# Picking the third chunk's x by one-hot matmuls, and loading the fourth's alone

**Profile.** How to read it: one execution, slowest core, us unless ns; L and a number is a source line. 1 busy time by engine, 2 the same in 40 slices (tenths; PEclk the granted TensorE clock), 3 DMA queues, 4 the chain that set the end, 5 groups by cost and what they waited for, 6 DMA issues and landing times.

```text
span 440.9 us, 2955 instructions
## 1 busy us (share of the span) xinstructions
PE 421.9 (96%) x1034; PEld 193.6 (44%) x1034; DVE 298.3 (68%) x280; ACT 34.9 (8%) x61; POOL 251.6 (57%) x203
## 2 busy tenths in 40 slices
PE   8799993699999999999999999999999999999997
PEld 3456441344444444444444444444444444444444
DVE  1245760788787787878787877778778787788310
ACT  1025000000000000000000000000000000000212
POOL 5777887888888887858884888588805000000000
PEclk9999998699999999999999999999999999999999
DMA  7400154350744282347314750575056504031000
GB/s 247 124 5 7 18 94 114 139 108 14 215 131 85 38 284 55 47 113 218 81 19 91 244 97 13 106 239 107 7 103 234 98 2 86 12 65 30 1 0 2
DMA packets 25010, 40.72 MB, mean 92 GB/s; under 512 B 6971, under 2 KB 11969, under 8 KB 24866
## 3 DMA queue, kind: packets, MB, share of 16 engines
q10 hardware_dynamic: 10320, 17.72, 19.8%
q0 software_dynamic: 10224, 19.69, 15.8%
q1 hardware_dynamic: 4450, 3.11, 2.5%
HBM read 23.65 MB, written 1.12 MB: 56 GB/s over the span
## 4 chain that ended last, share of the span: by engine, by line
PE 81%; POOL 11%; issue 3%; DMA 3%; DVE 0%; SPq 0%; ACT 0%; DVEq 0%; POOLq 0%
PE acc L294 57%; PE acc L282 20%; POOL e L237 11%; PE acc L315 2%; PE h_ps L305 2%; DMA x<-x_pair,index_sb 1%; DMA e<-table,rows_sb 1%; DMA starts_sb<-table_starts 1%; PE acc L324 0%; DMA x_pair<-e 0%; POOL x L248 0%; DVE prod L476 0%; SPq L214 0%; SPq L219 0%; POOL rows_sb L255 0%
## 5 line engine op out<-in xcount | busy, mean ns | idle before, releaser
L294 PE MATMUL acc<-prod,w_sb 128*128 128x512 f32 x640 | 277.9, 592 | 0.0
L495 DVE TENSOR_TENSOR prod<-x,h 128x1024 f32<-128x1024 f32 x160 | 194.3, 1224 | 61.1 <-PE acc L294 29.8
L237 POOL DMA_INDIRECT e<-table,rows_sb x162 | 206.4, 1274 | 49.3 <-issue 48.8
L294 PEld LDWEIGHTS acc<-prod,w_sb 128*128 128x128 f32 x640 | 121.6, 190 | 152.7 <-issue 152.7
L282 PE MATMUL acc<-prod,w_sum 128*128 128x512 f32 x224 | 100.9, 603 | 11.4 <-DVE prod L476 11.4
L476 DVE TENSOR_TENSOR prod<-x 128x1024 f32<-128x1024 f32 x48 | 58.6, 1226 | 44.4 <-PE acc L294 16.5
L282 PEld LDWEIGHTS acc<-prod,w_sum 128*128 128x128 f32 x224 | 43.2, 194 | 66.2 <-issue 66.2
L248 POOL DMA_INDIRECT x<-x_pair,index_sb x35 | 44.2, 1264 | 34.2 <-DVE prod L495 16.1
L407 ACT ACTIVATE h_direct<-acc 128x512 f32<-128x512 f32 x16 | 9.6, 597 | 177.7 <-PE acc L282 177.7
L426 ACT ACTIVATE cur<-acc 128x512 f32<-128x512 f32 x16 | 9.6, 597 | 172.7 <-PE acc L294 172.7
L508 DVE TENSOR_REDUCE zin_b<-cur 128x32 f32<-128x512 f32 x16 | 10.9, 679 | 14.6 <-ACT cur L426 14.6
(11 more groups left out here) (26 smaller groups left out, 43.1 us busy)
## 6 DMA issues: line engine op xcount, KB each, us to landing
h<-h_direct ACTq DMA_DIRECT2D x60, 256.0 KB, 5.9
e<-table,rows_sb POOLq DMA_INDIRECT x162, 3.2
w_sb<-w SPq DMA_DIRECT2D x1, 1280.0 KB, 11.5
x_pair<-e SPq DMA_DIRECT2D x42, 24.4 KB
x<-x_pair,index_sb POOLq DMA_INDIRECT x35, 5.6
wt_sb<-wt ACTq DMA_DIRECT2D x1, 512.0 KB, 9.6
w_ij<-w0a ACTq DMA_DIRECT2D x1, 448.0 KB, 4.0
w_ji<-w0b ACTq DMA_DIRECT2D x1, 448.0 KB, 7.6
```

What stands on the lines that cost most here:

```text
L237: pool.indirect_dma_start(out=e[:, c % ES, k * D:(k + 1) * D], out_offset=None, in_=table, in_offset=bass.IndirectOffsetOnAxis(ap=rows_sb[ ...
L294: ins = nc.tensor.matmul(acc1[c % 2][:, :], w1_sb[:, t, :], prod[:, u % RING, n, :], start=(t == 0), stop=(t == TILES1 - 1))
L495: nc.vector.tensor_tensor(prod[:, u % RING, :, :], x_at(c)[:, a, :].unsqueeze(1).broadcast_to([P, 2, NC]), h[:, c % 2, 2 * q:2 * q + 2, :] ...
```

**Starting point.**

| | before |
|---|---|
| median of 3 runs | 443.27 us (441.71 to 444.27) |
| the profiled execution's own time | 442.7 us |
| span of its profile | 440.9 us |
| TensorE matmul busy | 421.9 us (96%) |
| VectorE busy | 298.3 us (68%) |
| GpSimd busy | 251.6 us (57%) |
| ScalarE busy | 34.9 us (8%) |

**Task.**

```python
e = jnp.stack([tbl_0[ids[:, 0]], ..., tbl_38[ids[:, 38]]], axis=1)      # 512 x 39 x 16
z0 = jnp.einsum('bid,bjd->bdij', x0, x0).reshape(B, D, F0 * F0)          # x0 = e
cur0 = jax.nn.relu(jnp.einsum('bdk,kl->bld', z0, W0))                    # W0: 39*39 x 128
next_h, direct0 = jnp.split(cur0, 2, axis=1)
z1 = jnp.einsum('bid,bjd->bdij', x0, next_h).reshape(B, D, F0 * Fk)      # Fk = 64
cur1 = jax.nn.relu(jnp.einsum('bdk,kl->bld', z1, W1))                    # W1: 39*64 x 128
z = jnp.sum(jnp.concatenate([direct0, cur1], axis=1), axis=-1)
h = jnp.concatenate([z, dense_ctx], axis=1)
h = jnp.maximum(h @ W_top1 + b_top1, 0.0)
h = jnp.maximum(h @ W_top2 + b_top2, 0.0)
y = h @ W_top3
```

**Patch.** Chunk 2 (the third) is picked on TensorE as chunks 0 and 1 are: 11 gathers in place of 10, 15 one-hot matmuls ahead of layer 1 of chunk 1, five copies by ScalarE. Chunk 3 then has no partner and is loaded alone (`load_one`) from a DRAM tensor of half the width. From chunk 4 on pairs are loaded as before. ScalarE takes the sums of chunk 0's layer 1 out of PSUM and then chunk 2's x. The products of zeros at the start are 18 in place of 15.

```diff
--- before.py
+++ after.py
@@ -25,7 +25,7 @@
 
 PARTS = 3
 GATHERS = 10
-PICKED = 2
+PICKED = 3
 PICK_GATHERS = 11
 IDS = PICKED * PICK_GATHERS + (CH - PICKED) * GATHERS
 TAIL_P = PARTS * F
@@ -64,7 +64,7 @@
 L0_AT = 3
 AHEAD = 4
 ES = 3
-WARM_UP = 15
+WARM_UP = 18
 RING = 4
 XS = 2
 PC = 2 * NC
@@ -109,8 +109,9 @@
         b2_sb = sb("b2_sb", [P, M2])
 
         e = sb("e", [P, ES, PICK_GATHERS * D])
-        x_pair = [None] + [nc.dram_tensor(f"x_pair{m}", [FR, PC], F32, kind="Internal").ap()
-                           for m in range(1, CH // 2)]
+        x_one = nc.dram_tensor("x_one", [FR, NC], F32, kind="Internal").ap()
+        x_pair = [None, None] + [nc.dram_tensor(f"x_pair{m}", [FR, PC], F32, kind="Internal").ap()
+                           for m in range(2, CH // 2)]
         x = sb("x", [P, XS, POS, PC])
         h_direct = sb("h_direct", [P, 2, NC])
         h = sb("h", [P, 2, HB, NC])
@@ -129,7 +130,7 @@
         y_ps = acc1[CH % 2]
         warm_ps = acc1[0]
         h0_ps = h1_ps
-        x_ps = [h1_ps + [acc1[1]], [acc1[1], acc0[1]] + h1_ps[:3]]
+        x_ps = [h1_ps + [acc1[1]], [acc1[1], acc0[1]] + h1_ps[:3], h1_ps[3:] + h1_ps[:3] + h1_ps[3:]]
 
         ids_in = sem("ids_in")
         index_in = sem("index_in")
@@ -183,10 +184,10 @@
 
 
         def gathered_of(c):
-            return 16 * (GATHERS * (c // ES + 1) + (1 if c % ES < PICKED else 0))
+            return 16 * (GATHERS * (c // ES + 1) + 1)
 
         def stored_of(c):
-            return X_STORED * (c // ES + (0 if c % ES < PICKED else 1))
+            return X_STORED * (c // ES)
 
         def loaded_of(m):
             return 16 * (m // XS + m % XS)
@@ -208,7 +209,7 @@
             sp.dma_start(w1_sb[:, :, :], w1).then_inc(w1_in, 16)
             for c in range(PICKED, CH):
                 sp.wait_ge(gathered[c % ES], gathered_of(c))
-                rows = x_pair[c // 2][:, c % 2 * NC:(c % 2 + 1) * NC]
+                rows = x_pair[c // 2][:, c % 2 * NC:(c % 2 + 1) * NC] if c > PICKED else x_one
                 for r in range(PARTS):
                     first = r * GATHERS * D
                     sp.dma_start(rows[0:F, first:first + GATHERS * D],
@@ -239,11 +240,18 @@
                         in_offset=bass.IndirectOffsetOnAxis(ap=rows_sb[:, at_k:at_k + 1], axis=0),
                     ).then_inc(gathered[c % ES], 16)
 
+            def load_one(c):
+                pool.wait_ge(x_stored[c % ES], stored_of(c))
+                for a in range(POS):
+                    pool.indirect_dma_start(
+                        out=x_at(c)[:, a, :], out_offset=None, in_=x_one[0:F, :],
+                        in_offset=bass.IndirectOffsetOnAxis(ap=index_sb[:, a:a + 1], axis=0),
+                    ).then_inc(x_in[c // 2][a], 16)
+
             def load_pair(m):
                 for c in (2 * m, 2 * m + 1):
                     pool.wait_ge(x_stored[c % ES], stored_of(c))
-                if m >= XS:
-                    pool.wait_ge(prod_ready, unit1(2 * (m - XS) + 1, U1 - 1) + 1)
+                pool.wait_ge(prod_ready, unit1(2 * (m - XS) + 1, U1 - 1) + 1)
                 for a in range(POS):
                     pool.indirect_dma_start(
                         out=x[:, m % XS, a, :], out_offset=None, in_=x_pair[m][0:F, :],
@@ -258,11 +266,15 @@
                 if n == 0:
                     gather(0, 0, PICK_GATHERS)
             gather(1, 0, PICK_GATHERS)
-            gather(2, 0, GATHERS)
+            gather(2, 0, PICK_GATHERS)
             gather(3, 0, GATHERS)
             gather(4, 0, AHEAD)
             pool.wait_ge(index_in, 16)
-            for m in range(1, CH // 2):
+            load_one(PICKED)
+            gather(4, AHEAD, GATHERS)
+            gather(5, 0, GATHERS)
+            gather(6, 0, AHEAD)
+            for m in range(2, CH // 2):
                 load_pair(m)
                 for c in (2 * m + 2, 2 * m + 3):
                     if c < CH:
@@ -330,6 +342,10 @@
                 for a in range(POS):
                     if c == 1 and a >= 2:
                         pe.wait_ge(h0_ready, a - 1)
+                    if c == 2 and a >= 1:
+                        pe.wait_ge(x_ready[1], POS)
+                    if c == 2 and a == POS - 1:
+                        pe.wait_ge(x_ready[2], 1)
                     for r in range(PARTS):
                         first = r * PICK_GATHERS * D
                         width = min(PICK_GATHERS * D, NC - first)
@@ -353,6 +369,8 @@
             pick(1)
             pe.wait_ge(w1_in, 16)
             for c in range(CH):
+                if c == 1:
+                    pick(2)
                 for k in range(U1):
                     if k == L0_AT and c == 0:
                         pe.wait_ge(x_ready[1], POS)
@@ -450,6 +468,10 @@
             for c in range(CH):
                 if c + 1 < CH:
                     take_h(c + 1)
+                    if c == 0:
+                        take_cur1(0)
+                        take_x(2)
+                        continue
                 else:
                     act.wait_ge(mlp_in, MLP_IN)
                     mlp(0)
@@ -466,7 +488,7 @@
                 for a in ((0, 1, 2), (3,), (), (REST,))[k]:
                     if c < PICKED:
                         dve.wait_ge(x_ready[c], a + 1)
-                    elif c % 2 == 0:
+                    elif c % 2 == 0 or c == PICKED:
                         dve.wait_ge(x_in[c // 2 % XS][a], loaded_of(c // 2))
                 u = unit0(c, k)
                 room(u)
```

**Effect.** Change in run time: -0.41%.

| | before | after |
|---|---|---|
| median of 20 runs each | 443.02 us (441.18 to 444.81) | 441.27 us (440.13 to 442.83) |
| ratio after / before | | 0.9959, 95% interval 0.9946 to 0.9972 |
| the profiled execution's own time | 442.7 us | 440.13 us |
| span of its profile | 440.9 us | 438.2 us |
| TensorE matmul busy | 421.9 us | 427.3 us |

The account below looks back on a forecast made before the run. TensorE's stream sets the end, but GpSimd's load holds the fifth chunk to about 124 us, 5.1 us ahead of 129.14, with perhaps half a microsecond of lower clock behind the new wait: 438.5 us, range 434.5 to 441.3.

Parts of the forecast that it names:

- The old wait ends and the pick is paid for it: TensorE at the third chunk: 13.0 us of wait and slow records go, a pick of about 4.6 us is added.
- GpSimd holds the fifth chunk: GpSimd's load of the fifth chunk's x moves to about 113.5 us; TensorE starts at about 124, not 120.7.
- The price of the clock: Behind the new wait of some 3 us at the next pair, lower clock costs perhaps half a microsecond.
- The products of zeros: Three more at the start fit into the 2.74 us wait for the first gathers, bringing 1 us or so at most.
- Later pairs have room: Pairs after that of the fifth chunk: claimed to have room; no size given.
- The strongest way to no gain: Fifth chunk's tiles land 11 us after issue, as the old pair's fourth, and the clock falls again: about 444 us.
- The rival, by which the pick's 4.5 us on TensorE ate the gain: Early-load experiment's rival: the pick, not the load, ate the gain; time within 1 us of 441.3; no chance given.

**Why the prediction was right in its mechanism and wrong in its size.**

The main cause of the measured outcome: the change removed a wait of 10.89 us for the third chunk's x, but a wait of 5.16 us came in its place at the fifth chunk, because the load of the fifth and sixth chunk's x goes out only when the sixth chunk's rows are gathered and stored (at 114.87 us), and TensorE's clock fell to half in it again. With eight of the sixth chunk's gathers left out, so that this load came early, the kernel took 433.42 us in place of 441.27; with TensorE merely kept busy through the wait it took 438.78. TensorE's own stream won 10.0 us (13.0 for the old wait and its slow records, less 4.35 for the pick, which is the one-hot matmuls that make the third chunk's x, and 1.4 from an earlier start); in the trace 5.2 of them went into the new wait and 2.2 into the lower clock behind it, and 2.7 were left. Forecast was 438.5 us, a gain of 4.8 us; the medians differ by 1.75.

Point by point:

- **The old wait ends and the pick is paid for it: right.** The prediction had 13.0 us won (the wait and the slow records behind it) and 4.6 us for the pick. The trace has no wait at the third chunk, and the pick moves what follows by 4.35 us (63.09 to 67.44).
- **GpSimd holds the fifth chunk: right, its start in part by luck.** It forecast a start at about 124 us; the trace has 124.26, against 129.14 before. On the way two errors cancel. The load was forecast from 113.5 us on, by the number of issues ahead of it, and came at 114.87: the list was done at about 112.9, and the last thing waited for was the sixth chunk's store. With four of the listed gathers put behind the load, GpSimd stood 9.13 us and the load still went out at 114.84. The forecast's pitch of 1.73 us between the tiles was too long in turn: VectorE had no product to make, and they went out 1.25 us apart.
- **The price of the clock: wrong, and this is the step that failed.** The prediction put "perhaps half a microsecond" on the lower clock behind a new wait of about 3 us, a figure for which it named no row; its one measured price, 2.11 us behind the 10.89 us wait, is four times that. The wait itself was 5.16 us, as TensorE arrived at it at 119.1 us and not at 120.7. The trace has 14 records in 8.38 us where 6.17 is usual, 2.21 us, about as much as those 2.11. The price did not follow the wait's length: behind waits of 5.2 to 10.9 us it was 2.1 to 2.3 us in four traces and 1.5 in a fifth (6.02 us of wait, 7.67 for the records). It is about half of the time from the start of the work until the granted clock is back, 4.1 to 4.5 us in the four and 2.9 in the fifth. Whether a wait of 3 us would have been charged stays open: one of 2.76 us (with the pick's price doubled) cost 0.1 us, one of 2.74 us at the start of the kernel before cost 1.7 us. With products of zeros in the wait these records took 6.25 us, and the kernel 2.5 us less. The Trainium skill, page "TensorE: Matmul & The Clock Gate", section "Part 1: The HAM clock gate", says that the throttled clock is the default and that activity releases it; the trace agrees: the granted clock fell to 0.50 while TensorE stood and came back 4.3 us after the work had begun. With 2.2 us in place of 0.5 the forecast of 438.5 becomes 440.2. The profiled execution took 440.13, but the forecast was of the median, 441.27, so this term explains 1.7 of the 2.8 us that were missed.
- **The products of zeros: mis-sized, with little effect on the end.** The prediction gave the three more of them at the start 1 us at most. TensorE's stream came 1.4 us earlier by them (the 40 records of the first chunk's layer 1 start at 51.08 against 52.48), since the first pick no longer waits 2.74 us and runs at full clock. In the trace of after that lengthened the new wait, whose end the load sets. With the 15 products of before the changed kernel took 441.83 us, 0.56 us more, with overlapping intervals; in that run's trace the load was 1.3 us later too, so that their share of the gain is not settled.
- **Later pairs have room: right.** No other wait for x holds TensorE in the trace of after.
- **The strongest way to no gain** (the tiles land 11 us after their issue, and the clock falls): its first half did not come, as the third tile landed in 5.3 us; its second half did.
- **What is left:** the median of 20 is 441.27, 1.1 us above the profiled execution, which was the fastest. In two other traces the fifth chunk started at 125.09 (with the gathers put behind the load) and 126.45 (with 15 products of zeros), as its tiles landed later or were issued later. Of the six traces in which TensorE waits at this pair, that of after has the fastest landing of the third tile (5.3 us; the others 5.4 to 6.2). That the ordinary execution of the changed kernel loses its microsecond there is likely, but no trace of one shows it.

The rival, by which the pick's 4.5 us on TensorE ate the gain, does not hold as the main cause: with two thirds of the pick left out the fifth chunk started at 124.21 us in place of 124.26, and the wait grew by what the pick had shrunk. A part of that time seems to reach the end: 1.2 of 2.5 us taken away, and 1.8 of 4.3 us added, in medians whose intervals overlap with the changed kernel's. With the time added, the sixth chunk's stores took longer (3.92 us in place of 1.58 for their second part) and the load went out 1.5 us later. TensorE's progress sets when ScalarE sends out the four transfers that spread h over its tile, and these lie differently against the sixth chunk's gather and stores in each trace: from the last gather to the load passed at most 8.3 us in the kernel before (transfers of h from 112.8 us, behind the stores), 9.4 with most of the pick left out (from 100.1), 10.1 in the changed kernel (from 102.6) and 12.2 with the time added (from 106.8, beside the stores). That these transfers slow the stores fits this, but it was not tried by itself.

**What to carry to other kernels.**

When a wait on a producer's chain of transfers is removed, follow that chain to its next delivery before counting the gain: only what the next delivery allows is won, here 4.9 of about 10 us. Ask which event of that chain comes last (here the last gather's landing and store, not the count of issues), and price a wait of TensorE as its length plus a restart: behind waits of 5.2 to 10.9 us the next records cost 1.5 to 2.3 us more. When the wait can't be removed, unneeded products in it can give the restart back, 2.5 us here.

**What the runs showed of the hardware that I had not expected.**

- The clock fell at different times of standing: about 2.6 us after TensorE's last record in the changed kernel (119.1 to 121.7), about 4.7 us after it in the kernel before (69.8 to 74.5). A wait of 2.76 us left it at 1.00 all through (in the run with the doubled pick, 14 records in 6.25 us), while behind a wait of 2.74 us at the start of the kernel before the first pick took 5.39 us in place of 3.71, with a granted clock of 0.50 from 20 to 23 us. Here are TensorE's stretches in the kernel before, around its long wait:

```profile
74.00:74.50 0.50, 0.00 (x0) 1.00 0.96 385
74.50:75.00 0.50, 0.00 (x0) 0.54 0.68 164
...
80.00:84.00 4.00, 3.31 (x4) 0.50 0.37 136
```

- Work added to the engine that stands can make the kernel faster (438.78 against 441.27 us) or slower (443.09) by where it is put: put into the wait it held the clock; put ahead of the pick it also moved ScalarE's transfers, from 102.6 to 106.8 us in the one trace, and there the load that TensorE waited for went out 1.5 us later.
